# A negated mean added in place of a mean subtracted, in the second norm of a WKV and feed-forward kernel

**Profiler page.** How to read it: one execution, slowest core, us unless ns; L and a number is a source line. 1 busy time by engine, 2 the same in 40 slices (tenths; PEclk the granted TensorE clock), 3 DMA queues, 4 the chain that set the end, 5 groups by cost and what they waited for, 6 DMA issues and landing times.

```text
span 115.7 us, 1982 instructions
## 1 busy us (share of the span) xinstructions
PE 88.8 (77%) x675; PEld 75.1 (65%) x675; DVE 91.0 (79%) x140; ACT 83.1 (72%) x155; POOL 78.8 (68%) x110
## 2 busy tenths in 40 slices
PE   0025672573999997899791899999999996799980
PEld 0013551453888896788590789888888884788850
DVE  0357799999989999999989925995999891574641
ACT  4233869893999999989989429766999935386700
POOL 4358840979945989958999803898990889747210
PEclk9999999999999999999999599999999999999998
DMA  3799999100000000000000020002002020041022
GB/s 81 249 330 362 365 387 347 56 0 0 3 6 0 3 3 0 0 0 6 0 0 0 0 91 0 6 0 91 0 6 91 5 89 0 0 139 48 0 96 96
DMA packets 7859, 8.54 MB, mean 74 GB/s; under 512 B 420, under 2 KB 7592, under 8 KB 7848
## 3 DMA queue, kind: packets, MB, share of 16 engines
q1 hardware_dynamic: 7840, 8.39, 21.8%
q10 hardware_dynamic: 8, 0.00, 0.0%
HBM read 6.29 MB, written 2.10 MB: 73 GB/s over the span
## 4 chain that ended last, share of the span: by engine, by line
PE 33%; DVE 22%; POOL 18%; issue 10%; DMA 8%; SPq 4%; POOLq 1%; ACT 1%
PE ps_h L868 15%; PE ps_o L893 14%; POOL z L289 9%; DMA xs<-in_x 8%; DVE state L617 7%; POOL act_hi L297 6%; DVE numden L626 3%; DVE st L579 3%; PE ps_z L843 2%; DVE quot L636 2%; DVE y_neg L644 2%; DVE xs L651 2%; SPq L214 2%; SPq L211 2%; PE ps_y L831 2%
## 5 line engine op out<-in xcount | busy, mean ns | idle before, releaser
L297 POOL TENSOR_SCALAR act_hi<-act 128x512 f16<-128x512 f32 x28 | 22.4, 799 | 14.5 <-ACT act L435 13.0
L868 PE MATMUL ps_h<-zT_hi,w1T 128*128 128x256 f16 x112 | 26.4, 276 | 0.7 <-DVE zT_lo L659 0.7
L893 PE MATMUL ps_o<-w2T,act_hi 128*128 128x256 bf16 x112 | 26.6, 275 | 0.1
L893 PE MATMUL ps_o<-w2T,act_lo 128*128 128x256 bf16 x112 | 26.6, 275 | 0.0
L868 PE MATMUL ps_h<-zT_lo,w1T 128*128 128x256 f16 x112 | 26.3, 276 | 0.0
L428 ACT ACTIVATE hq<-ps_h 128x512 int16<-128x512 f32 x32 | 18.9, 592 | 10.2 <-PE ps_h L868 9.9
L664 DVE SCALAR_TENSOR_TENSOR act_lo<-act,act_hi 128x512 f16<-128x512 f32 x28 | 19.9, 715 | 7.9 <-POOL act_hi L297 7.9
L289 POOL TENSOR_SCALAR z<-xs,st,root 128x256 f32<-128x256 f32 x16 | 22.7, 1426 | 0.7
L617 DVE TENSOR_TENSOR_SCAN state<-decay_row,ps_wkv 128x512 f32<-128x512 f32 x16 | 19.4, 1210 | 0.0
L435 ACT ACTIVATE act<-hq 128x512 f32<-128x512 int16 x32 | 19.2, 629 | 0.2
L579 DVE BATCH_NORM_STATS2 st<-xs 128x6 f32<-128x512 f32 x16 | 11.2, 698 | 7.4 <-DMA xs<-in_x 7.4
(11 more groups left out here) (61 smaller groups left out, 155.5 us busy)
## 6 DMA issues: line engine op xcount, KB each, us to landing
xs<-in_x SPq DMA_DIRECT2D x8, 256.0 KB, 7.5
ev_nat<-in_ctx SPq DMA_DIRECT2D x8, 256.0 KB, 6.6
w_nat<-in_L_ffn_W SPq DMA_DIRECT2D x2, 1024.0 KB, 8.8
out_dram<-xs SPq DMA_DIRECT2D x8, 256.0 KB, 2.1
par_rows<-in_L_xattn_time_decay ACTq DMA_DIRECT2D x1, 1.0 KB
par_rows<-in_L_xattn_time_first ACTq DMA_DIRECT2D x1, 1.0 KB
```

What stands on the lines that cost most here:

```text
L297: PL.tensor_scalar(act_hi[:, m % A_BUF, :], act[:, m % A_BUF, :], A_SCALE, 1.0, ALU.mult, ALU.mult).then_inc(hi_ready, 1)
L868: last = PE.matmul(ps_h[:, m % 2, j * GT:(j + 1) * GT], high_words(weights) if split else weights, part[g % 2][:, h * GT:(h + 1) * GT], st ...
L893: last = PE.matmul(ps_o[:, g % 2, i * C:(i + 1) * C], part[:, m % A_BUF, j * GT + i * T:j * GT + (i + 1) * T], weights, start=(f == 0 and ...
```

**Timings so far.**

| | us |
|---|---|
| median of 3 runs | 117.81 (116.53 to 119.49) |
| the profiled execution, its own time | 117.51 |
| its span | 115.7 |
| TensorE matmul busy | 88.8 |
| VectorE busy | 91.0 |
| ScalarE busy | 83.1 |
| GpSimd busy | 78.8 |

**Reference program.**

```python
def reference(x, ctx_2048, time_decay, time_first, W1, W2):   # x, ctx: (16, 128, 256) f32
    x = x + wkv(time_decay, time_first, layernorm(x), ctx_2048)  # k = layernorm(x), v = ctx
    h = einsum('bsd,fd->bsf', layernorm(x), W1)               # W1: (1024, 256)
    q = clip(round(h / 0.1), -32768, 32767)
    return x + einsum('bsf,df->bsd', gelu(q * 0.1), W2)       # W2: (256, 1024)

def layernorm(x):
    return (x - mean(x)) / sqrt(var(x) + 1e-5)                # over the 256 channels

# wkv, step t of each (batch, channel): num = e^-w * num + e^k * v, den = e^-w * den + e^k,
# y = (num + e^(u+k) v) / (den + e^(u+k)), written with a running maximum
```

**Patch.** The second norm takes the same form as the first: GpSimd writes the negated mean too (`nmean`, now with a place for each norm), and z is x plus the negated mean, times the root. That is one more operation of 128x2 for each of the 8 groups (`nmean`, line 256 of the new file), and an addition with `nmean` in place of a subtraction with `st2` in the 16 operations on z.

```diff
-        nmean = sb("nmean", [P, NB])
+        nmean = sb("nmean", [P, 2, NB])
...
-            def variance_of(k, g, st):
+            def moments_of(k, g, st):
...
                 PL.tensor_scalar(ve[:, k, b], st[:, b, 2], 1.0 / C, EPS, ALU.mult, ALU.add).then_inc(moments[k], 1)
...
+                PL.tensor_scalar(nmean[:, k, b], st[:, b, 1], -1.0, 1.0, ALU.mult, ALU.mult).then_inc(moments[k], 1)
+                pool.wait_ge(moments[k], 2 * (g + 1))
                 PL.tensor_tensor(root[:, k, b], ve[:, k, b], minus_half[:], ALU.pow).then_inc(rooted[k], 1)
...
             def roots2(g):
                 pool.wait_ge(stats2, g + 1)
-                variance_of(1, g, st2)
-                pool.wait_ge(moments[1], g + 1)
-                root_of(1, g)
+                moments_of(1, g, st2)
...
-                    last = PL.tensor_scalar(z[g % 2][:, i, :], xs[:, b, :], st2[:, b, 1:2], root[:, 1, b:b + 1],
-                                            ALU.subtract, ALU.mult)
+                    last = PL.tensor_scalar(z[g % 2][:, i, :], xs[:, b, :], nmean[:, 1, b:b + 1],
+                                            root[:, 1, b:b + 1], ALU.add, ALU.mult)
```

The lists of GpSimd, ScalarE, VectorE and TensorE are ordered anew; the diff moves calls all through them. The number of table loads of ScalarE stays, and the list of SyncE too. Two lines of it, from GpSimd's list and from TensorE's:

```diff
-            high_part(23)
             roots2(7)
             norm2(7)
+            high_part(23)
```

```diff
                 project(21, split=split)
+                turn_z(7)
                 project(22, split=split)
-                turn_z(7)
+                hidden(27, split=split)
                 project(23, split=split)
-                hidden(27, split=split)
```

More of the change, by code:

```diff
@@ L716, in _ @@
             statistics2(2)
-            products(3)
-            z_low(1)
             scan(5, 0)
-            divide(3)
+            add_attention(3)
+            combine(5, 0)
             products(4)
             scan(5, 1)
-            add_attention(3)
-            combine(5, 0)
+            statistics2(3)
             divide(4)
-            statistics2(3)
-            low_part(4)
             z_low(2)
@@ L739, in _ @@
             products(5)
-            low_part(7)
+            z_low(3)
             divide(5)
             products(6)
+            add_attention(5)
+            low_part(7)
+            divide(6)
+            statistics2(5)
+            low_part(8)
             add_ffn(0)
-            divide(6)
-            low_part(8)
-            add_attention(5)
+            z_low(4)
             low_part(9)
-            z_low(4)
-            statistics2(5)
+            scan(7, 0)
             low_part(10)
@@ L752, in _ @@
             low_part(11)
-            scan(7, 0)
+            statistics2(6)
             low_part(12)
@@ L756, in _ @@
             low_part(13)
[L757 removed]
+            z_low(5)
             low_part(14)
[L759 removed]
             combine(7, 0)
@@ L767, in _ @@
             products(7)
+            low_part(18)
             divide(7)
-            low_part(18)
+            low_part(19)
             z_low(6)
-            low_part(19)
+            add_attention(7)
+            low_part(20)
+            statistics2(7)
             add_ffn(3)
-            low_part(20)
-            add_attention(7)
-            statistics2(7)
             low_part(21)
             low_part(22)
+            add_ffn(4)
             low_part(23)
+            z_low(7)
             low_part(24)
-            add_ffn(4)
-            z_low(7)
             low_part(25)
-            add_ffn(5)
             low_part(26)
             low_part(27)
+            add_ffn(5)
             low_part(28)
@@ L899, in rest @@
             def rest(split):
+                turn_wkv(5, 0)
+                hidden(4, split=split)
+                turn_y(3)
                 turn_wkv(5, 1)
-                hidden(4, split=split)
+                project(2, split=False)
                 hidden(5, split=split)
-                turn_y(3)
+                turn_wkv(6, 0)
                 hidden(6, split=split)
                 turn_z(2)
+                project(3, split=False)
+                turn_y(4)
                 hidden(7, split=split)
-                project(3, split=False)
@@ L908, in rest @@
-                turn_wkv(6, 0)
-                turn_y(4)
-                project(4, split=split)
+                turn_wkv(6, 1)
                 hidden(8, split=split)
-                turn_wkv(6, 1)
+                turn_z(3)
                 hidden(9, split=split)
-                turn_z(3)
                 hidden(10, split=split)
                 turn_wkv(7, 0)
+                project(4, split=split)
+                hidden(11, split=split)
                 project(5, split=split)
-                hidden(11, split=split)
+                turn_wkv(7, 1)
@@ L919, in rest @@
+                project(6, split=split)
+                hidden(12, split=split)
+                turn_y(5)
+                hidden(13, split=split)
                 turn_z(4)
-                turn_wkv(7, 1)
-                hidden(12, split=split)
-                project(6, split=split)
-                hidden(13, split=split)
+                hidden(14, split=split)
                 project(7, split=split)
-                turn_y(5)
-                hidden(14, split=split)
+                turn_y(6)
@@ L927, in rest @@
                 hidden(15, split=split)
                 project(8, split=split)
-                turn_y(6)
+                hidden(16, split=split)
                 project(9, split=split)
-                hidden(16, split=split)
+                hidden(17, split=split)
+                turn_z(5)
                 project(10, split=split)
-                hidden(17, split=split)
+                hidden(18, split=split)
                 project(11, split=split)
-                hidden(18, split=split)
@@ L997, in _ @@
             hidden(2, split=False)
+            ask_weights()
             turn_wkv(4, 0)
             hidden(3, split=False)
-            ask_weights()
+            turn_wkv(4, 1)
             project(0, split=False)
-            turn_wkv(4, 1)
             turn_y(2)
+            turn_z(1)
             project(1, split=False)
-            turn_wkv(5, 0)
-            turn_z(1)
-            project(2, split=False)
             pe.wait_ge(inexact_ready, 2)
```

187 lines of the change are left out of this document (92 added, 95 removed).

**Estimate beforehand.** VectorE was taken to bound up to about 64 us, TensorE from there to 96.4. Gains 4.5 + 1.5 + 0.2 = 6.2 us, less 0.6 and 0.5, net 5.1: median about 112.7 us, range 109.4 to 118.4.

**Outcome.** New time over old: 0.9461, so faster.

| | before | after |
|---|---|---|
| median, us (4 runs each) | 117.93 | 111.08 |
| the profiled execution, its own time | 117.51 | 111.03 |
| its span | 115.7 | 109.2 |

The ratio is 0.9461, 95% interval 0.9378 to 0.9544: 5.4% faster. The forecast was 112.7, the range 109.4 to 118.4. The runs of before scatter over 3 us (116.53 to 119.49), those of after over 0.3 (111.03 to 111.33). Ratios here compare undisturbed runs with undisturbed runs of before on the same chip, so 1 less the ratio is often smaller than the medians suggest.

A forecast was written before the change was run, and what follows sets the result against it.

The forecast's parts named there:

- 0.41 was taken: z on GpSimd: with an addition each operation takes 0.41 us, a pair 0.81 instead of 2.44.
- 0.6 on the path: Added nmean on GpSimd: 0.28 us each, on the path twice, so 0.6 us taken off the gain.
- The middle, 4.5 us: Turns of z up to group 4: TensorE comes forward 4.5 us of 6.1, about 3.4 plus 1.1 of clock.
- The bound by VectorE: Up to 64 us VectorE is full, so TensorE can come forward there only by about 3.4 us plus the clock.
- The clock's part: Behind the turn of group 4: without the wait TensorE's clock doesn't fall to 0.55, worth 1.1 us.
- The 1.73 us before the turn of group 0 I count as nothing: TensorE's wait before the first turn of z: covered by VectorE, so a shorter z gains 0 there.
- The end, 1.5 + 0.2: Last turn of z: its 1.60 us wait shrinks to about 0.1, gaining 1.5; one later project fills idle time, 0.2.
- Collisions and new waits, 0.5: Taken off the gain: 0.5 us for one collision of a short z with a VectorE product that moves.
- filled twice: TensorE's 2.86 us wait before the turn of group 4: removed by a shorter z and by 3.5 us of work moved ahead.
- The rival in which z stays slow: Per-partition operands are the price, so z stays at 1.22 us: 120.1 us, between 118 and 121.5; chance 0.18.

The follow-up runs named there:

- e3: Kernel before with thirteen GpSimd operations appended after the last sum, varying subtraction or addition, operands, steps and size; two-step subtraction 1.22 us against 0.56 with per-partition operands.
- e4: Kernel after without the eight added nmean operations, z adding the mean itself (output not the reference's); 110.56 us, ratio 0.9545.
- e7: Kernel before with the added nmean and the addition for groups 2, 3 and 4 only; 113.84 us, ratio 0.9821.
- e6: Kernel before with the added nmean and the addition for group 0 only; 116.69 us, ratio 0.9925.
- e8: Kernel before with the added nmean and the addition for group 7 only; 116.68 us, ratio 0.9933.
- e9: Kernel before in its old order with the new form of z, plus only the end of the new order; 110.28 us, ratio 0.951.
- e10: Kernel before in its old order with the new form of z, run again beside the new order; 110.92 us, ratio 0.9576.
- e1: Kernel before with only the new form of the second norm (added nmean and addition), every list in its old order; 110.68 us, ratio 0.9572.
- e2: Kernel after with the subtraction and without the second nmean, so the new order alone; 114.98 us, ratio 0.9901.
- e5: Kernel after, unchanged, run again for a comparison of orders on one chip; 111.49 us, ratio 0.9617.
- e12: e9 with z of group 5 moved ahead of the high part of piece 13 on GpSimd; 109.80 us, ratio 0.9384.

**Why the prediction was right.**

**z.** The mechanism was right: the subtraction was the price, not the operands (e3, for forms with two steps). The size was a little off: 0.41 was taken, 0.56 came, because the two operands that the forecast let go for free cost 0.07 each. A pair is 1.10 us instead of 0.81, the saving of a group 1.34 instead of 1.63. The Trainium skill (GPSIMD Engine Reference, Elementwise: side-by-side cycle accounting) gives 1.03 cycles an element to bodies of at most two operations, by the forecast's estimate 0.22 us for 256 elements. The additions and multiplications in two steps agree (0.41 us, less the 0.19 of a tiny operation), and a subtraction in two steps doesn't: 1.07 less 0.19 is four times that. Nor do the forms with one step (0.86).

**`nmean`.** Predicted 0.28 each and 0.6 on the path. The rows show 0.27 to 0.28 from start to start. What it costs on the path isn't shown: e4's median is 0.5 to 0.9 lower, of which the choice of chip can make 0.4.

**The middle, 4.5 us.** e7's trace gives 4.7 up to the turn of group 4 and 3.5 after the next wait. The bound by VectorE held: in the kernel after it is busy in each of the 23 us from 41 to 64. The clock's part held too, with about 1.2 us in e7; the trace of e3, the kernel before with nothing added until its last sum, shows the fall again:

```profile
64.10:67.40 3.30, 3.30 (x18) 2.61 (x17) 2.75 (x4) 0.48 (x2) 2.12 (x2) 0.51 0.24 79
```

**The step that failed: "The 1.73 us before the turn of group 0 I count as nothing".** Its short z was worth 1.1 us at VectorE's next addition of y and still 0.9 at the last turn of z (e6), where 1.06 was all that z less `nmean` had on offer. The forecast gave two reasons for zero: VectorE's busy share, 16.66 of 17.00, and that its next steps don't wait for the feed-forward part. Neither stands up in the rows of before. VectorE's addition at 33.49 does wait for the turn of y (0.34 us), and that turn stands in TensorE's list behind `hidden` of group 0, which can't start before z is turned. The rest of this wait was covered by a longer operation: `y_neg` took 1.40 us instead of 0.69, beside `ev_nat` on GpSimd, and a stretched operation counts as busy; 0.34 and 0.71 together are 1.05. So up to 33.49 what looked bound by VectorE was bound by the late z, through TensorE.

**The end, 1.5 + 0.2.** 1.05 us of waiting went with the short z in e8's trace, and 0.6 with the new end of the lists (e9 against e10, in medians): 1.7, as predicted. The first is one trace's, the second is within the scatter of the runs, so that they meet the 1.7 exactly is in part luck.

**Collisions and new waits, 0.5.** They were larger: 1.25 us before the turn of y of group 7 in the kernel after, which no term named.

**The sum.** 5.1 us were predicted. The span gave 6.5 (115.7 to 109.2). TensorE is 4.7 + 1.1 = 5.8 us ahead behind the turn of group 4; plus the 1.60 and less the 1.25 this is 6.15, against 6.2 read at the last turn of z, and 0.3 more come behind it. Against the forecast, group 0 brought about 1.1 that stood at nothing, and the new wait took 0.75 more than the 0.5 allowed. What group 0 leaves of the 5.8, and the end (1.60 + 0.3), are 4.7 and 1.9 against 4.5 and 1.7, and `nmean`, for which the forecast took off another 0.6, is already in them. The median of 112.7 is off by 1.6 us; it would be off by more if the two largest misses didn't pull against each other.

**What was credited to the order.** The forecast had the 2.86 us "filled twice", by a short z and by work. Each filling works alone: e1 has the one and is at 0.9572, e2 the other, with the rest of the new order, and is at 0.9901. Both together are not better than e1. The rival in which z stays slow was priced at 120.1; e2 is what it would have been but for the added `nmean`, and came to 114.98. What its price overlooked is seen in e2's trace, where the turn of group 4 has no wait and no lower clock follows: the new order takes both away with z as slow as before. That it is the move of `turn_z(4)` wasn't tried by itself.

**What to carry to other kernels.**

On GpSimd a subtraction as one of the two steps of a TENSOR_SCALAR is worth avoiding, even at the price of a small operation that negates the operand: measure the form alone, with nothing beside it, before ordering work around its cost. An engine that is busy all the time doesn't prove that an upstream wait is free: compare its operations in that stretch with the same ones elsewhere, since a stretched one can cover a wait, and see for whom its short waits are. And when a costly operation has become short, try the short form in the old order first: here it gave everything, and a new end and one swap in the old order then gave more than a new order of all lists.

**What was not expected of the hardware.**

- A TENSOR_SCALAR on GpSimd with one step takes 0.86 us for 256 elements, with two steps (additions or multiplications, immediate numbers) 0.41 (e3, one operation of each).
- The kernel before scatters by 3.3 us over the 17 runs beside e5 (115.65 to 118.97), and e8 by 3.8. The kernels in the new order scatter by 0.3 to 0.9, with z short or long, and those in the old order with a short z by 0.8 to 1.4. Before and e8 have the wait of 2.86 us, and a lower clock behind it (0.55 in before). So has e6, which scatters by 2.8. But e7 has no such wait and scatters by 2.5 as well, and its trace has a lower clock earlier, so what makes the scatter stays open: one execution of each has a profile.
- A fall doesn't follow from the wait alone. e10 and e12 both wait 2.2 us before the first turn of y. e10 has a lower clock near 22 us, e12 doesn't (the first line is e10's):

```profile
20.00:24.00 4.00, 3.35 (x17) 2.95 (x18) 4.00 (x7) 3.40 (x8) 3.14 (x7) 0.63 0.17 57
20.00:24.00 4.00, 1.79 (x14) 1.56 (x15) 4.00 (x7) 3.39 (x8) 2.97 (x5) 1.00 0.16 51
```
